# Check of a two-layer graph network: six pieces in flight, weights prepared elsewhere in the order

## What was changed

Each piece of the check gets its place in SBUF from a small table made at build time: beside the seven old places there are nine more, each open only in a stretch of pieces where its memory is free (`lay_out`). Up to six pieces of each kind are in flight, with one semaphore per piece pair. The sums of the pairs' places are made in the loop that compares them; the split of W into high and low parts moves from behind the last `rest_z` to before piece 28 on VectorE (ahead of piece 26 on ScalarE), and `select_nodes` moves behind the last `rest_z`. At the start TensorE takes the strip's products between the turning of W and the head weights, with a buffer of its own for the first strip's pattern, and the copies of the head weights on ScalarE move behind row sum 3. Some small pieces of VectorE's work beside the strips change places.

```diff
 CHUNK = 512
-A_PARTS = 4
-T_PARTS = 3
+PIECES = 6
 HC = H // CT
...
         late = [at(f"late{i}", (176 + 4 * i) * K, [P, LATE, P], F32R) for i in range(3)]
+        late_first = at("late_first", 192 * K, [P, LATE, P], F32R)
         a_vec = at("a_vec", 188 * K + 512, [P, 2])
...
         e_cols = [at("e_cols0", 144 * K, [P, NB, P], F32R), at("e_cols1", 120 * K, [P, NB, P], F32R)]
-        a_part = [at(f"a_part{i}", part_at * K, [P, CHUNK]) for i, part_at in enumerate((192, 196, 188, 190))]
-        t_part = [at(f"t_part{i}", part_at * K, [P, CHUNK]) for i, part_at in enumerate((194, 198, 200))]
-        pair_at = at("pair_at", 104 * K, [P, OB * MORE, PAIRS])
+        a_part = {place: at(f"a_part{place}", place * K, [P, CHUNK]) for place in (192, 196, 188, 190, 144, 146, 104, 92)}
+        t_part = {place: at(f"t_part{place}", place * K, [P, CHUNK]) for place in (194, 198, 200, 148, 150, 106, 108, 94)}
         pair_any = at("pair_any", 110 * K, [P, OB, P])
...
         def late_cols(k):
-            return late[(k + 2) % 3]
+            return late[(k - 1) % 3] if k else late_first
...
         ahead = 34
+        marks_from, marks_until, early_until, block_5_from, block_3_from = 5, 16, 13, 16, 24
+        def places_of(c, always, between, until, after_5, after_3):
+            return [*always, *(between if marks_from <= c < until else ()), *(after_5 if c >= block_5_from else ()),
+                    *(after_3 if c >= block_3_from else ())]
+        def lay_out(*places):
+            last, laid = {}, []
+            for c in range(NC):
+                place = min(places_of(c, *places), key=lambda one: last.get(one, -1))
+                laid.append((place, last.get(place)))
+                last[place] = c
+            return laid
+        a_laid = lay_out((192, 196, 188, 190), (144, 146), early_until, (104,), (92,))
+        t_laid = lay_out((194, 198, 200), (148, 150), marks_until, (106, 108), (94,))
+        def parts_of(c):
+            k, lo, hi = chunks[c]
+            return a_part[a_laid[c][0]][:, 0:hi - lo], t_part[t_laid[c][0]][:, 0:hi - lo]
...
                 k, lo, hi = chunks[c]
-                sp.dma_start(a_part[c % A_PARTS][:, 0:hi - lo], adj_b[k][:, lo:hi]).then_inc(part_in[c % A_PARTS], 16)
+                sp.dma_start(parts_of(c)[0], adj_b[k][:, lo:hi]).then_inc(piece_in[c % PIECES], 16)
...
                 k, lo, hi = chunks[c]
-                sp.dma_start(t_part[c % T_PARTS][:, 0:hi - lo], adj_tb[k][:, lo:hi]).then_inc(turned_in[c % T_PARTS], 16)
+                sp.dma_start(parts_of(c)[1], adj_tb[k][:, lo:hi]).then_inc(piece_in[c % PIECES], 16)
+            sp.wait_ge(unit_done, 1)
             load_part(0)
...
             load_part(3)
-            for c in range(T_PARTS, NC):
-                if c >= A_PARTS:
-                    sp.wait_ge(checked, c - A_PARTS + 1)
+            for c in range(3, NC):
+                if c == marks_from:
+                    sp.wait_ge(counted, 1)
+                if c == block_5_from:
+                    sp.wait_ge(block_done, KEPT - 5)
+                if c == block_3_from:
+                    sp.wait_ge(block_done, KEPT - 3)
+                if c >= PIECES:
+                    sp.wait_ge(compared, c - PIECES + 1)
+                if c >= 4:
+                    if a_laid[c][1] is not None:
+                        sp.wait_ge(checked, a_laid[c][1] + 1)
                     load_part(c)
-                sp.wait_ge(compared, c - T_PARTS + 1)
+                if t_laid[c][1] is not None:
+                    sp.wait_ge(compared, t_laid[c][1] + 1)
                 load_turned(c)
...
             def check(c):
-                k, lo, hi = chunks[c]
-                t = a_part[c % A_PARTS][:, 0:hi - lo]
+                t = parts_of(c)[0]
                 act.wait_ge(scaled, c + 1)
...
                 keep_turned(m)
-            keep_weights()
             sum_rows(1)
...
                     lead_v(k - 1)
+                if k == 3:
+                    keep_weights()
             lead_v(NB - 1)
...
                 nc.scalar.dma_start(x_t[b][:], x_b[b]).then_inc(xo_in, 16)
-            checks(24, 29)
+            checks(24, 26)
             nc.scalar.copy(wa_both[:, :, 0, :], wa[:]).then_inc(wsplit_hi, 1)
-            checks(29, 30)
             act.wait_ge(wx_in, 16)
             nc.scalar.copy(w_part[0][:], w_raw[:]).then_inc(wsplit_hi, 1)
-            checks(30, ahead - 1)
+            checks(26, ahead - 1)
             act.wait_ge(block_done, KEPT)
-            checks(ahead - 1, ahead)
             nc.scalar.dma_start(wo_raw[:], wo_v).then_inc(near.wo_in.sem, 16)
             nc.scalar.dma_start(bob[:], row_of(b_out)).then_inc(near.b_in.sem, 16)
+            checks(ahead - 1, ahead)
...
                 rows_here(dve, k)
-                if k >= 3:
+                if k >= 4:
                     dve.wait_ge(unit_done, k - 2)
...
                 e, q = divmod(g, NB // 4)
+                if g == 0:
+                    dve.wait_ge(checked, early_until)
+                    dve.wait_ge(compared, marks_until)
                 dve.wait_ge(e_turned, g + 1)
...
                 k, lo, hi = chunks[c]
-                a, t = a_part[c % A_PARTS][:, 0:hi - lo], t_part[c % T_PARTS][:, 0:hi - lo]
-                dve.wait_ge(part_in[c % A_PARTS], 16 * (c // A_PARTS + 1))
-                dve.wait_ge(turned_in[c % T_PARTS], 16 * (c // T_PARTS + 1))
+                a, t = parts_of(c)
+                dve.wait_ge(piece_in[c % PIECES], 32 * (c // PIECES + 1))
                 nc.vector.scalar_tensor_tensor(out=t, in0=a, scalar=1.0, in1=t, op0=ALU.mult, op1=ALU.not_equal,
...
                 dve.wait_ge(block_done, KEPT - 5)
-                for n in range(OB * MORE):
-                    nc.vector.tensor_scalar(pair_at[:, n, :], count_up[:, 0:PAIRS], pair_spot[:, n:n + 1], None, ALU.is_equal).then_inc(pairs_at, 1)
+                for k in range(MORE):
+                    for b in range(OB):
+                        n, places = b * MORE + k, pair_any[:, b, :]
+                        if k == 0:
+                            step = nc.vector.tensor_scalar(places, count_up[:, 0:PAIRS], pair_spot[:, n:n + 1], None, ALU.is_equal)
+                        else:
+                            dve.wait_ge(pairs_at, OB * (k - 1) + b + 1)
+                            step = nc.vector.scalar_tensor_tensor(out=places, in0=count_up[:, 0:PAIRS], scalar=pair_spot[:, n:n + 1], in1=places,
+                                                                  op0=ALU.is_equal, op1=ALU.add)
+                        step.then_inc(pairs_at, 1)
                 dve.wait_ge(e_turned, 2 * NB // 4)
...
                 nc.vector.tensor_copy(pair_vals[:, :, 1, :], idx_f[:, :, 1:SLOTS]).then_inc(pairs_at, 1)
-                dve.wait_ge(pairs_at, OB * MORE + 2)
-                nc.vector.tensor_reduce(pair_any[:], pair_at[:].rearrange("p (b k) i -> p b i k", k=MORE), AX.X, ALU.add).then_inc(pairs_summed, 1)
...
-            beside = {2: lambda: (take_norm(), diag_faults()), 3: split_root, 4: lambda: best(0), 5: lambda: best_at(0), 6: lambda: best(1),
+            beside = {1: diag_faults, 2: split_root, 3: take_norm, 4: lambda: best(0), 5: lambda: best_at(0), 6: lambda: best(1),
                       12: lambda: best_at(1), 14: lambda: (bounds(), validity())}
...
                     rest_v(k - 1)
-                if k == 1:
+                if k == 3:
                     square_norms()
...
             rest_z(LATE + 5)
-            checks(22, 30)
-            less_diag(1)
-            rest_z(LATE + 6)
-            select_nodes()
-            checks(30, ahead)
-            less_diag(0)
-            rest_z(LATE + 7)
+            checks(22, 28)
             dve.wait_ge(wsplit_hi, 2)
...
             nc.vector.tensor_tensor(w_part[1][:], w_raw[:], w_part[0][:].bitcast(F32), ALU.subtract).then_inc(wsplit_lo, 1)
+            checks(28, 32)
+            less_diag(1)
+            rest_z(LATE + 6)
+            checks(32, ahead)
+            less_diag(0)
+            rest_z(LATE + 7)
+            select_nodes()
...
-            def late_unit(k):
+            def late_unit(k, js=range(LATE)):
...
                 pe.wait_ge(v_ready, k + 1)
-                for j in range(LATE):
-                    if k == 0 and j == LATE - 1:
-                        norms()
-                        pe.wait_ge(norm_got, 1)
+                for j in js:
+                    if k == 0 and j < CT:
+                        pe.wait_ge(w_kept, j + 1)
                     for n, v in enumerate((v_hi, v_lo)):
...
                         mm.then_inc(late_done, 1)
-                if k < NB - 1:
+                if k < NB - 1 and LATE - 1 in js:
                     mm.then_inc(unit_done, 1)
...
-            def score_weights():
+            def turn_weights():
                 pe.wait_ge(w_in, 16)
...
                     mm.then_inc(w_step, 1)
+            def score_weights():
                 pe.wait_ge(vec_ready, 2)
...
```

(20 more changed lines are left out.)

## The computation

```python
# x: 2048 x 512, adj: 2048 x 2048 (sparse, symmetric, normalised), 16 heads of 32
n = (adj + adj.T) * 0.5 + eye(2048);  dinv = n.sum(1) ** -0.5;  n = dinv[:, None] * n * dinv[None, :]
x = layernorm(x + adj @ (n @ x))
seq = (x @ W_seq).reshape(2048, 16, 32)
scores = leaky_relu((seq @ a1)[:, :, None] + (seq @ a2)[:, None, :])   # by head, nhd,d->hn
attn = softmax(scores + (1 - adj) * -65500.0)
hidden = (attn @ seq) @ W_out + b_out
x = layernorm(x + elu(hidden))
```

## The kernel as it stood

| what | value |
|---|---|
| time, median of 3 (lowest to highest) | 259.53 us (258.44 to 262.43) |
| the profiled execution's own time, and its span on the slowest core | 256.72 us, 254.9 us |
| spans of the 8 cores | 245.1 to 254.9 us |
| busy: TensorE, VectorE, ScalarE, GpSimd | 209.8, 171.2, 127.5, 24.8 us |
| chain that ended last: VectorE, DMA, TensorE, ScalarE | 37%, 24%, 17%, 9% |
| largest piece of that chain, `t_part<-adj_t` by DMA | 17% |
| DMA moved | 47.22 MB, mean 185 GB/s |

### Its profile

One profiled execution on the slowest core, in us unless ns is written; L12 is line 12 of the kernel. 1 busy time (PEld: TensorE's weight loads), 2 busy tenths in 40 slices (PEclk: granted clock), 3 DMA queues, 4 the chain that ended last, 5 costly groups with the idle time before them and its releaser, 6 DMA issues.

```text
span 254.9 us, 3007 instructions; the slowest of 8 cores (245.1 to 254.9 us)
## 1 busy us (share of the span) xinstructions
PE 209.8 (82%) x1001; PEld 171.8 (67%) x1001; DVE 171.2 (67%) x389; ACT 127.5 (50%) x231; POOL 24.8 (10%) x50
## 2 busy tenths in 40 slices
PE   0279899889999899999994899999962959995940
PEld 0179687668877688878883787888841758874720
DVE  1330499965697798797429699743598887387580
ACT  2631887587778066606418331726376115822620
POOL 8100130112112000003000000030000220000000
PEclk9999999999999999999999599999995799999595
DMA  3999479999999235835994871897867800110011
GB/s 89 258 349 323 176 232 306 320 341 320 335 353 328 79 113 119 267 92 121 286 327 82 275 160 47 199 320 174 258 118 162 282 8 0 43 39 13 0 42 55
DMA packets 19239, 47.22 MB, mean 185 GB/s; under 512 B 2176, under 2 KB 5264, under 8 KB 16784
## 3 DMA queue, kind: packets, MB, share of 16 engines
q1 hardware_dynamic: 17280, 41.44, 55.8%
q10 hardware_dynamic: 1488, 2.88, 3.7%
q0 software_dynamic: 448, 2.62, 2.9%
HBM read 46.41 MB, written 0.53 MB: 184 GB/s over the span
## 4 chain that ended last, share of the span: by engine, by line
DVE 37%; DMA 24%; PE 17%; ACT 9%; issue 6%; SPq 2%; POOL 1%; POOLq 0%; ACTq 0%; DVEq 0%
DMA t_part<-adj_t 17%; PE acc L1366 5%; DMA w_early<-w_seq 4%; DMA a_ring<-adj 4%; DVE a_part L997 4%; DVE t_part L993 4%; ACT a_part L693 3%; ACT a_part L691 3%; PE acc L1397 3%; DVE z_lo L893 2%; DVE v_lo L883 2%; DVE late L862 2%; DVE kept L864 2%; PE acc L1380 2%; DVE top_val L897 2%
## 5 line engine op out<-in xcount | busy, mean ns | idle before, releaser
L691 ACT ACTIVATE a_part<-a_part,exps 128x512 f32<-128x512 f32 (+3 forms) x40 | 26.1, 654 | 60.6 <-DVE a_part L997 60.5
L1366 PE MATMUL acc<-v_hi,late 128*128 128x512 f32 x128 | 52.4, 409 | 4.1 <-DVE v_lo L883 3.1
L1380 PE MATMUL acc<-v_hi,kept 128*128 128x512 f32 x128 | 51.4, 402 | 0.0
L1366 PE MATMUL acc<-v_lo,late 128*128 128x512 f32 x128 | 51.4, 402 | 0.0
L1380 PE MATMUL acc<-v_lo,kept 128*128 128x512 f32 x128 | 50.6, 395 | 0.0
L993 DVE SCALAR_TENSOR_TENSOR t_part<-a_part,t_part 128x512 f32<-128x512 f32 (+3 forms) x40 | 24.3, 607 | 26.8 <-DMA t_part<-adj_t 26.7
L1366 PEld LDWEIGHTS acc<-v_hi,late 128*128 128x128 f32 x128 | 25.0, 195 | 11.9 <-issue 5.7
L654 ACT ACTIVATE junk<-a_ring 128x2048 bf16<-128x2048 f32 x14 | 26.7, 1908 | 11.2 <-DMA a_ring<-adj 11.2
L1366 PEld LDWEIGHTS acc<-v_lo,late 128*128 128x128 f32 x128 | 25.0, 196 | 5.1
L1380 PEld LDWEIGHTS acc<-v_hi,kept 128*128 128x128 f32 x128 | 24.6, 192 | 5.0
L1380 PEld LDWEIGHTS acc<-v_lo,kept 128*128 128x128 f32 x128 | 24.5, 191 | 5.0
(11 more groups left out here) (252 smaller groups left out, 317.1 us busy)
## 6 DMA issues: line engine op xcount, KB each, us to landing
a_ring<-adj SPq DMA_DIRECT2D x14, 1024.0 KB, 9.0
a_part<-adj SPq DMA_DIRECT2D x28, 256.0 KB, 7.0
t_part<-adj_t SPq DMA_DIRECT2D x28, 256.0 KB
x_tile<-x SPq DMA_DIRECT2D x16, 256.0 KB, 8.8
own_rows<-adj SPq DMA_DIRECT2D x2, 1024.0 KB, 9.6
w_early<-w_seq SPq DMA_DIRECT2D x1, 1024.0 KB, 10.6
rs_row<-rs_flat SPq DMA_DIRECT2D x1, 1024.0 KB, 11.4
w_raw<-w_seq ACTq DMA_DIRECT2D x1, 1024.0 KB, 7.9
```

The lines of the kernel that those rows point to most:

```text
L691: nc.scalar.activation(t, t, ACT.Square, scale=2.0, bias=exps[:, 2:3]).then_inc(squared, 1)
L1366: mm = nc.tensor.matmul(acc[:, j, :], late_cols(k)[:, j, :], v[:, k, :], start=(k == 0 and n == 0), stop=(k == NB - 1 and n == 1))
L1380: mm = nc.tensor.matmul(acc[:, bank, :], kept[:, j, k, :], v[:, k, :], start=(k == 0 and i == 0), stop=(k == NB - 1 and i == 1))
```

## On the chip

Faster: a run takes 4.2% less time than it did.

The changed kernel took 248.83 us (median of four executions, 247.72 to 253.02), the kernel before 259.75 us beside it. The ratio is 0.958 with a 95% interval of 0.949 to 0.967. Measured a second time as a control, the same code took 248.84 us and the ratio was 0.952 (0.946 to 0.959). So it is faster by about 4.5%, some 11 us.

The account below looks back on a forecast made before the run. TensorE, with the most work, was taken to hide most of VectorE's waits. Terms 7.3 + 4.4 + 2 + 2.5 + 1 = 17.2 us, less 4, gave 13 us off 259.5: 246.5 us, range 240.5 to 254.5.

Parts of the forecast that it names:

- Both TensorE waits (7.3 + 4.4 us) go: Middle stage: with six pieces in flight, nearly all of TensorE's 7.3 us z_lo wait and 4.4 us marks wait goes.
- 2 us of clock come back: After the marks wait: 84 matmuls ran at clock 0.84 against 93 later; some 2 us return if TensorE does not pause.
- The start gives 2.5 us: Start: strip 0's work fills TensorE's W turning and head weights, partly waiting for ScalarE's copies; 2.5 us counted.
- W split 1 us net: Before the first norm: w_lo's split, 2.20 us, leaves the chain; select_nodes takes its place for about as long; 1 us net.
- Pairs' places lie in slack: VectorE's pairs' places: the small savings lie in slack, with no term in the sum.
- 4 us are taken off, above all for further rows that arrive later beside deeper queues: Deduction of 4 us for new waits, above all extra rows arriving later beside deeper piece queues, and for VectorE's own work.

## Afterwards

### Why the prediction was right, and by what

(The control, below, is the changed kernel measured a second time. The marks are the 0/1 patterns of the further rows, z_lo is the low part of a block of the first product; VectorE writes both for TensorE.) The prediction said 246.5 us, with 240.5 to 254.5 as its range; the kernel took 248.8. The direction and the main reason held, and several terms were off. The terms came to 17.2 us before 4 us were taken off for new waits, and the time moved by 10.9. So the terms were 6.3 us too large, and most of that was made good by a deduction whose main stated reason did not occur. That the forecast came within 2.3 us is in that part luck.

**The main cause is the depth of the buffers for the pieces of the check.** With the old four places for pieces of `adj` and three for `adj_t` put back and everything else left new, the mean span of the eight cores (the cores' mean) went from 241.3 to 249.1 us and the slowest core from 248.8 to 255.8. The two were measured on different chips, between which the kernel before differed by up to about 1 us, so the 7.8 us are far above that. VectorE works through a fixed list; when it waits for a piece of `adj_t`, all that stands behind it (marks, z_lo) waits too, and TensorE waits for those. From the kernel before to the changed one VectorE's waits fell from a median of 24.2 us per core to 12.9, and TensorE's two waits, for the marks and for the last z_lo, from 4.2 and 4.6 us to 0.9 and 0.7; with the old places put back they were 25.0, 4.0 and 4.4 us.

- *Both TensorE waits (7.3 + 4.4 us) go.* The mechanism was right, the size was taken from the slowest core of one execution. Over the cores the medians were 4.6 and 4.2 us, 8.8 together, and 7.2 of them went. On the slowest core of the control 3.5 us for the marks remained. Undoing the extra places from piece 16 on alone brought the z_lo wait back to 3.1 us and cost 2.8 us; undoing the early ones as well cost 5.0 more and delayed the marks.
- *2 us of clock come back.* The nine missing matmuls it was worked out from also hold the 1.31 us in which TensorE stood still in that window (20.00 - 18.69), which were counted already in the 4.4 us. The size came out near what the slow pace cost on that core, some 2.6 us: behind the wait twelve transposes took 2.44 us instead of 1.23, and six products 2.71 us instead of 1.36. What came back is only partly seen. The stretch from 140 to 160 us went from a granted clock of 0.84 with 84 matmuls to 0.91 with 91 on the slowest cores; on the control's core 3, which did not wait there, it is 1.00 with 96. Over 88 to 195 us the mean granted clock of the eight cores went from 0.969 to 0.980, an estimated 1.2 us (1.1% of 107 us), and was 0.949 with the old buffers. The gain is there where the wait goes, and cannot be told apart from it.
- *The start gives 2.5 us.* With the old start put back the kernel took 2.1 us more on the cores' mean and 3.1 on the slowest core. It was measured on another chip than the control; the kernel before differed by up to about 1 us between the two. At the end of the strips it was 3.5 us; the rest was given back in the middle stage. The head weights were said to wait in part for ScalarE's copies; the trace has no such wait. Their 32 matmuls ran one behind the other in 6.64 us, and on four of the eight cores in 3.5 to 3.9 (last section).
- *W split 1 us net.* From the last z_lo to the first norm only 0.25 us are won, as select_nodes takes 2.18 us where w_lo took 2.20. Yet with the split and select_nodes put back where they were the kernel took 1.9 us more on the cores' mean (2.8 on the slowest core). The traces do not show by what: with a range of 2.9 us over its executions, and half of the difference there before the edit acts, it may be partly chance. That is open.
- *Pairs' places lie in slack.* Not tried by itself. On core 3 this work of VectorE went from some 6.2 us (12 comparisons of 0.28 us and a sum of 2.90) to 4.0 (2 of 0.28 and 10 of 0.35). It also gives room: the 6 KB that held the comparisons are where three of the extra places for pieces (104, 106 and 108) now lie.
- *4 us are taken off, above all for further rows that arrive later beside deeper queues.* This reason was wrong. The two gathers of further rows landed after a median of 12.8 us over the cores before and 11.6 in the control (the kernel with the old buffers: 12.7). The deeper queue did not delay them. What came later were the pieces themselves (below). And VectorE got a new wait, 1.9 to 4.2 us on each of the control's eight cores, for ScalarE's high part of W in its new place; the kernel before has none there. VectorE still waits 12.9 us for pieces, and the slowest core still waits for its marks.

The parts undone one by one cost 7.8, 2.1 and 1.9 us, 11.8 together, and the whole change moved the cores' mean by 10.1 us (251.4 to 241.3), or 11.3 by all executions on the control's chip (252.7 to 241.4); the metric, the slowest core, moved by 10.9 and 12.2 in the two measurements.

Why depth helps is seen in how long one piece takes. On the control's slowest core a 256 KB piece of `adj_t` landed 8.2 us after its issue at the median, and one issued beside the gathers of whole rows took 15.8 us in the chain. The first line is that core's, the second that of core 0 of the kernel before:

```profile
t_part<-adj_t SPq DMA_DIRECT2D x28, 256.0 KB, 8.2
```

```profile
t_part<-adj_t SPq DMA_DIRECT2D x28, 256.0 KB, 5.5
```

The landing time itself grows with the depth: the medians were 5.0 to 5.8 us on the six cores of the kernel before that have one, and 6.6 to 8.2 us on the control's eight.

The Trainium skill, "DMA: Bandwidth & Descriptors", section "Anatomy of one DMA — SWDGE (gpsimd) path", gives about 2.0 us fixed and the bytes over 436 GB/s for a DMA issued from GpSimd; by that a 256 KB piece alone would take an estimated 2.6 us. In the control the fastest transfer of `adj_t` on each core, of 64 to 256 KB and issued from SyncE, landed after 2.4 to 4.8 us; no run here shows a 256 KB piece alone, and how the median's 8.2 us is spent among other transfers was not taken apart.

VectorE, by the chain's lines, needs about 1.36 us for a full piece (0.70 + 0.66 us). While it takes piece after piece, a landing time of 8.2 us asks for about six in flight, and the 5.5 us of the shallower queue for about four. This is an estimate from the durations, and the runs bear it out only in direction. The table gives `adj_t`, for which VectorE waits, five places for pieces 5 to 23 and six only from piece 24 on, and VectorE still waited 12.9 us. A uniform depth of four, five or more than six was not tried.

### What to carry to other kernels

Where an engine checks or streams in a fixed order between work that others wait for, divide the landing time of a transfer, as the trace shows it under load, by the engine's time per piece: that is a first estimate of how many must be in flight. Read the landing time again with the deeper queue, as here it went from about 5.5 to about 7 us. Memory that is free for only a part of the kernel will do for the places. Take the size of a wait from the median over the cores and not from the slowest core of one execution: here the latter gave 11.7 us for two waits whose medians were 8.8. Count the time in which an engine stands still only once, also when a term is read from a count of matmuls. And work moved off the chain brings little if other work of the same length is put in its place (0.25 us here).

### What was not expected

**One core in a neighbouring pair is often the slow one, and it is not always the same.** In the control's execution the gathers of further rows landed after a median of 15.8 us on core 1 and 9.8 on core 0, 15.6 on core 5 and 10.8 on core 4; the spans were 246.9 and 238.3, 245.9 and 239.1 us. For cores 1 and 0:

```profile
DMA to landing us min/median/max: 14.0/15.8/17.6
```

```profile
DMA to landing us min/median/max: 8.6/9.8/10.9
```

In the profiled execution of the kernel with the old place of the split it was cores 1, 3, 5 and 6 that had 14.8 to 15.6 us, while 0, 2, 4 and 7 had 9.2 to 11.4. The part of a core's time that its middle stage loses goes with this: cores with a 15 us gather waited 3.4 to 5.0 us for their marks there. The Trainium skill, "HBM Reference", section "Specifications (TRN2)", states that the two cores of a pair share the bandwidth of their HBM; the alternation between neighbours fits that, but no run here kept one core of a pair silent, so it is not shown.

**The head weights ran at half pace only in the old order, and not on every core.** On the slowest core of the kernel before, the 32 small matmuls of the head weights took 6.64 us and strip 0's products behind them followed each other every 0.43 us (512 columns in 0.43 us are 1.2 GHz; 0.23 us is the pace later). On the control's slowest core strip 0 comes first, reaches the pace of 0.23 us at 19.1 us, and the same 32 small matmuls take 3.47 us; its products then go at 0.43 us from 26.3 to 29.3 us. In the profiled executions with the old order the 32 matmuls took 6.8 us on 16 of 24 cores and 3.7 to 4.1 on the other eight; in those with the new order they took 3.6 to 3.7 us on all 40. (These are durations to the end of the last; the chain's 6.64 and 3.47 end where the next begins.) The granted clock of the rows does not show the slow start: it reads 1.00 from 18.0 to 24.4 us on the one core and from 21.7 to 25.1 us on the other, so here the level is told by the pace. TensorE in the kernel before (start us, us; the step from start to start is the pace), then in the control:

```profile
25.46 0.63 PE L1366 MATMUL acc<-v_hi,late 128*128 128x512 f32 x1
25.88 0.63 PE L1366 MATMUL acc<-v_lo,late 128*128 128x512 f32 x1
26.31 0.63 PE L1366 MATMUL acc<-v_hi,late 128*128 128x512 f32 x1
```

```profile
19.33 0.40 PE L1409 MATMUL acc<-v_hi,late_first 128*128 128x512 f32 x1
19.57 0.39 PE L1409 MATMUL acc<-v_lo,late_first 128*128 128x512 f32 x1
19.79 0.40 PE L1409 MATMUL acc<-v_hi,late_first 128*128 128x512 f32 x1
```
